# One signal for two sums, in the visits of two graph layers

**Profiler page.** One profiled execution on the slowest core, in us unless ns is written; L12 is line 12 of the kernel. 1 busy time (PEld: TensorE's weight loads), 2 busy tenths in 40 slices (PEclk: granted clock), 3 DMA queues, 4 the chain that ended last, 5 costly groups with the idle time before them and its releaser, 6 DMA issues. The chain is left out here.

```text
span 3670.1 us, 48622 instructions
## 1 busy us (share of the span) xinstructions
PE 2735.8 (75%) x12850; PEld 2175.9 (59%) x12850; DVE 2489.6 (68%) x5847; ACT 1554.9 (42%) x5077; POOL 2221.0 (61%) x2162
## 2 busy tenths in 40 slices
PE   4587676677777744846788788888888664999973
PEld 4344444456666643736666666666666563999962
DVE  6367888889999887566666666666666576444448
ACT  6882000059999841134333333333333242333334
POOL 0477777777777705664577777777777420655520
PEclk8788777789999955968866766667777655999985
DMA  5333333334444324832344444444444633222234
GB/s 156 102 104 99 87 88 88 91 108 114 116 115 113 107 67 94 179 106 84 101 131 133 132 132 132 132 131 133 132 132 131 94 125 123 71 71 72 72 102 150
DMA packets 220767, 408.50 MB, mean 111 GB/s; under 512 B 51598, under 2 KB 134545, under 8 KB 220371
## 3 DMA queue, kind: packets, MB, share of 16 engines
q0 software_dynamic: 102192, 279.12, 28.3%
q1 hardware_dynamic: 118308, 126.27, 11.6%
HBM read 342.96 MB, written 62.28 MB: 110 GB/s over the span
## 5 line engine op out<-in xcount | busy, mean ns | idle before, releaser
L534 POOL DMA_INDIRECT arena<-h_table,arena x1712 | 1740.2, 1016 | 603.9 <-issue 450.2
L548 DVE TENSOR_TENSOR arena<-arena,ps 128x260 f32 (+1 forms) x1712 | 719.3, 420 | 332.2 <-PE ps L1216 129.1
L2206 PE MATMUL ps<-arena 128*128 128x260 f32 x1760 | 701.1, 558 | 180.0 <-DVE arena L548 175.8
L2206 PEld LDWEIGHTS ps<-arena 128*128 128x128 f32 x1760 | 458.1, 279 | 384.9 <-DVE arena L548 222.3
L1216 PE MATMUL ps<-arena 128*128 128x256 f32 x1664 | 507.6, 426 | 181.6 <-DVE arena L884 104.1
L1216 PEld LDWEIGHTS ps<-arena 128*128 128x128 f32 x1664 | 315.5, 209 | 300.4 <-DVE arena L884 198.9
L717 ACT ACTIVATE arena<-arena 128x112 f16<-128x112 f16 x1568 | 444.8, 377 | 19.8 <-DVE arena L983 19.7
L2073 ACT ACTIVATE ps<-arena 128x32 f32<-128x32 f32 x110 | 22.1, 201 | 746.1 <-DVE arena L2129 746.1
L2188 PEld LDWEIGHTS ps<-arena 128*128 128x128 f32 x1760 | 284.7, 246 | 12.1 <-issue 4.5
L884 DVE TENSOR_SCALAR arena<-arena 128x128 f32<-128x128 f32 x832 | 290.6, 350 | 0.4
L2188 PE MATMUL ps<-arena 128*128 x1760 | 273.5, 292 | 4.3 <-issue 4.3
(11 more groups left out here) (520 smaller groups left out, 4303.6 us busy)
## 6 DMA issues: line engine op xcount, KB each, us to landing
arena<-visit_lanes SPq DMA_DIRECT2D x110, 256.0 KB, 3.5
arena<-h_table,arena POOLq DMA_INDIRECT x1712, 2.8
arena<-in_L_ffn_w SPq DMA_DIRECT2D x32, 512.0 KB, 7.2
xn_table<-arena SPq DMA_DIRECT2D x14, 896.0 KB, 4.1
slot_out<-arena SPq DMA_DIRECT2D x21, 512.0 KB, 3.8
arena<-y_rows SPq DMA_DIRECT2D x12, 896.0 KB, 9.4
h_table<-arena SPq DMA_DIRECT2D x7, 924.0 KB, 4.2
h_table<-arena SPq DMA_DIRECT2D x7, 896.0 KB, 4.2
```

The costliest lines, as they stand in the source:

```text
L534: pool.indirect_dma_start(slot[:, 0:width], None, table, bass.IndirectOffsetOnAxis(ap=idx, axis=0)).then_inc(done, 16)
L548: dve.tensor_tensor(to, to, bank(b, width), ALU.add).then_inc(gnn_add, 1)
L2206: pe.matmul(bank(sum_bank(g * U + u), ACC_W), hot[:, g % 3, u, :], rows[r][:, u, 0:ACC_W], start=True, stop=True).then_inc(gnn_ps, 1)
```

**Timings so far.**

| | before |
|---|---|
| time, median of 3 (lowest to highest) | 3674.22 us (3668.93 to 3676.6) |
| profiled execution | 3671.8 us, span 3670.1 us |
| TensorE matmul / weight load busy | 2735.8 / 2175.9 us (75% / 59%) |
| VectorE busy | 2489.6 us (68%) |
| ScalarE busy | 1554.9 us (42%) |
| GpSimd busy | 2221.0 us (61%) |
| line 534, the gathers of all visits, x1712 | 1740.2 us, 1016 ns each |
| line 548, the adds, x1712 | 719.3 us, 420 ns each |
| line 1216, sums of layer 0 (two passes each) | 154 to 1284 us of the span |
| line 2206, sums of layer 1 (two passes each) | 1798 to 2924 us of the span |

**Task.**

```python
xn = _layernorm(x)
# layer 0: weighted sums of source rows by destination; attention with elu(q)+1, elu(k)+1
msgs = edge_val[:, None] * node_features[edge_src]
agg = segment_sum(msgs, edge_dst, num_segments=N_NODES)
gnn0 = relu(agg @ W + b)
context = einsum('bhnd,bhne->bhde', k, v)
D_inv = 1.0 / maximum(einsum('bhnd,bhd->bhn', q, k_sum), 1e-06)
attn = einsum('bhnd,bhde->bhne', q, context) * D_inv[..., None]
# layer 1: sums of rows by source, weighted by a softmax over each node's edges (4 heads)
e = leaky_relu(h_l[row] + h_r[col], 0.2)
msg = softmax_over_row(e)[:, :, None] * h[col]
gnn1 = segment_sum(msg, row, num_segments=n)
```

**Modification.** Of each two sums only the second signals, by two at once. An add waits until its whole pair is summed. The side products of layer 0 and the look-ups of layer 1 but the first lose their semaphores; who read them waits for `gnn_ps` to reach the next pair behind them on TensorE, or drops the wait where an add ahead of it already waited that long. Left out here are the declarations of the semaphores.

```diff
         def add_sums(dve, n, tile, width, b, sums_before, adds_before):

-            dve.wait_ge(gnn_ps, n + (sums_before + 1))
+            dve.wait_ge(gnn_ps, n // 2 * 2 + (sums_before + 2))
             dve.wait_ge(gnn_add, n + adds_before)
             to = acc[:, ds(tile * ACC_W, width)]
...
         SLOTS_FOR_SORT = (GROUPS - 1 - SORT_AT) * U - U
         assert RANK_AT * U + (4 * T * 4 + 2) // 3 <= MID * U
+
+        def behind(g, u):
+            n = g * U + u + 1
+            return (n | 1) + 1

         def sort_op(g, u):
...
                         act.wait_ge(den_done, i + 1)
                         if i >= 2:
-                            act.wait_ge(rden_ps, i - 1)
+                            act.wait_ge(gnn_ps, behind(Q_AT + i, 7))
                         act.copy(rden_w[i % 2].rearrange("p (h f) -> p h f", h=8),
                                  rden[i % 2].unsqueeze(2).to_broadcast([P, 8, D // 8])).then_inc(rden_wide, 1)
                     if g < T:
                         i = g
-                        act.wait_ge(kv_ps, i + 1)
+                        act.wait_ge(gnn_ps, behind(i, 1))
                         if i >= 2:
                             act.wait_ge(k_done, i - 1)
-                            act.wait_ge(c_done, i - 1)
                         exp_relu(bank(4 + i % 2, D))
                         act.copy(v_ring[:, i % 2, :, 0:P], bank(4 + i % 2, D, D).rearrange("p (k n) -> p k n", k=KD)
...
                     if Q_AT <= g < Q_AT + T:
                         i = g - Q_AT
-                        act.wait_ge(q_ps, i + 1)
+                        act.wait_ge(gnn_ps, behind(Q_AT + i, 1))
                         if i >= 2:
                             act.wait_ge(q_done, i - 1)
...
                     if g < T and u == 5:
                         dve.wait_ge(kv_read, g + 1)
-                        if g >= 3:
-                            dve.wait_ge(c_done, g - 2)
                         features(dve, qf[g % 3], g % 2).then_inc(k_done, 1)
                     if g == MID and u == 0:
-                        dve.wait_ge(c_done, T)
                         for j in range(KD):
                             V.add(dve.tensor_tensor(ctx_m[:, j * P:(j + 1) * P],
...
                     if 0 <= i < T:
                         if u == 4:
-                            dve.wait_ge(den_ps, i + 1)
                             V.add(dve.tensor_scalar(rden[i % 2], bank(6, 8), D_MIN, None, ALU.max))
                         if u == 5:
...
                     i = g - Q_AT - 3
                     if 0 <= i < T and u == 1:
-                        dve.wait_ge(rden_ps, i + 1)
                         dve.tensor_tensor(qn[i % 2], qf[i % 3], bank(6, D), ALU.mult).then_inc(qn_done, 1)
                     i = g - Q_AT - 4
                     if 0 <= i < T and u == 2:
-                        dve.wait_ge(mix_ps, i + 1)
                         dve.wait_ge(x_back, (i + 1) * 16)
                         dve.tensor_tensor(tile_of(xres, i), x_ring[i % 3], bank(7, D), ALU.add).then_inc(mix_add, 1)
...
                                          wkvT[:, k * 2 * D:(k + 1) * 2 * D], start=(k == 0), stop=(k == KD - 1))
-                    last.then_inc(kv_ps, 1)

...
                                          v_ring[:, i % 2, k, :], start=False, stop=False, skip_group_check=True)
-                    last.then_inc(c_done, 1)

...
                                              tile_of(xres, i)[:, k * P:(k + 1) * P], start=(k == 0), stop=(k == KD - 1))
-                    last.then_inc(q_ps, 1)

...
                                          start=(k == 0), stop=(k == KD - 1))
-                    last.then_inc(den_ps, 1)

...
                         last = pe.transpose(bank(6, P, k * P), rden_w[i % 2][:, k * P:(k + 1) * P], ident)
-                    last.then_inc(rden_ps, 1)

...
                                          start=(k == 0), stop=(k == KD - 1))
-                    last.then_inc(mix_ps, 1)

...
                         if n >= V0_BANKS:
                             pe.wait_ge(gnn_add, n - V0_BANKS + 1)
-                        pe.matmul(bank(n % V0_BANKS, D), hot_w[:, g % 2, u, :], rows[:, n % RING, :], start=True,
-                                  stop=True).then_inc(gnn_ps, 1)
+                        last = pe.matmul(bank(n % V0_BANKS, D), hot_w[:, g % 2, u, :], rows[:, n % RING, :], start=True,
+                                         stop=True)
+                        if u % 2:
+                            last.then_inc(gnn_ps, 2)
                         side_work(g, u)
                 pe.wait_ge(gnn_ps, NVIS)
...
                 def hot_lanes(g):
                     dve.wait_ge(lane_in[g % 2], g // 2 * 16 + 16)
-                    if g >= 2:
-                        dve.wait_ge(look_ps, g - 1)
                     dve.tensor_scalar(hot_t[g % 2], lanes[g % 2], lane, None, ALU.is_equal).then_inc(hott_done, 1)

...
                     if u == 1:
                         dve.wait_ge(rows_done[r], g // R * (16 * U) + (ROWS_BEFORE[r] + 16 * U))
-                        dve.wait_ge(look_ps, g + 1)
+                        if g == 0:
+                            dve.wait_ge(look_ps, 1)
                         V.add(dve.tensor_tensor(score, look[:, :, 0:GH], rows[r][:, :, D:D + GH], ALU.add))
                     elif u == 2:
...
                         last = pe.matmul(bank(2 + g % 2, LW, u * LW), hot_t[g % 2][:, u * P:(u + 1) * P],
                                          lc[:, ds(tiles[u] * LW, LW)], start=True, stop=True)
-                    last.then_inc(look_ps, 1)
+                    if g == 0:
+                        last.then_inc(look_ps, 1)

                 look_up(0, load_tiles(pe, 0))
...
                             pe.wait_ge(msg_done, g * 2 + (u // HALF_U + 1))
                         pe.wait_ge(gnn_add, g * U + (ADDS_BEFORE + u + 1))
-                        pe.matmul(bank(sum_bank(g * U + u), ACC_W), hot[:, g % 3, u, :], rows[r][:, u, 0:ACC_W],
-                                  start=True, stop=True).then_inc(gnn_ps, 1)
+                        last = pe.matmul(bank(sum_bank(g * U + u), ACC_W), hot[:, g % 3, u, :], rows[r][:, u, 0:ACC_W],
+                                         start=True, stop=True)
+                        if u % 2:
+                            last.then_inc(gnn_ps, 2)


         W_E = KD * F1

```

More of the change, by code:

```diff
@@ L448, in gps_two_layers @@
             sem(n) for n in "ld_w w_ps w_sb xn_done tp_done xt_done h_ps h_sb h_st bias_in".split())
[L449 to L452, removed]
+        (ones_done, kv_read, k_done, c_sb, c_ps, c_back, q_read, q_done, den_done, rden_wide, qn_done, mix_add, x_back
+         ) = (sem(n) for n in "ones_done kv_read k_done c_sb c_ps c_back q_read q_done den_done rden_wide qn_done mix_add "
+              "x_back".split())
         slots_made = sem("slots_made")
```

**Estimate beforehand.** GpSimd's gathers were taken to fill every stretch, with VectorE as full in layer 0 and ScalarE in the sorting stretch. Delays of 16 and 19 us, 24 of these 35 taken, gave likeliest 3698 us, range 3668 to 3728.

**Outcome.** Run time went up by 1.4%.

The changed kernel took 3723.96 us (median of 7 runs, 3710.12 to 3727.92) against 3671.25 us (8 runs, 3668.93 to 3676.6): ratio 1.0136, 95% interval 1.0120 to 1.0151, so 52.7 us slower by the medians. The profiled execution took 3722.62 us, its span is 3720.9 us.

A forecast was written before the change was run, and what follows sets the result against it.

The forecast's parts named there:

- Signals are nearly free: On TensorE, sums follow at the pace of unsignalled products and met waits leave no VectorE gap: next to nothing gained.
- The way to the other side: In the visits, each of 856 signals PE gives up is worth 0.04 us: near 3640 us; faster given 0.16.
- In each stretch the gathers of GpSimd leave little room: Visits: gathers with 0.30 us issue each fill ranking (68 in 100 us), sorting (78) and layer 1 (389 in 500).
- Layer 1 stays: Second layer's visits: no time change, as VectorE waits there for gathered rows, not for sums.
- Ranking stretch: Layer 0: of VectorE's 80 waits for sums, 30 not hidden by register loads grow 0.55 us each: +16 us.
- Sorting stretch: Layer 0: sort product between sums 2 and 3 delays add 0.7, ScalarE 1.2 us, one group in three: 19 us.
- 24 of 35 us, since buffers absorb some: Layer 0's two delays, 16 us ranking and 19 us sorting, counted as 24 us because buffers absorb some.

**Why the prediction came out as it did.**

The kernel became 52.7 us slower (3671.25 to 3723.96 us), about all of it in the sorting half of layer 0 (the second half of its groups), where the time from the first to the last code of the sort went from 499.0 to 550.6 us. Two delays make it, and both come from telling of work later than it is done. The larger one is ScalarE's look at the queries. It now waits for sums 2 and 3 of a group, and in every third group a sort product stands between these that waits for ScalarE's own codes. With the queries' signal put back alone the changed kernel took 3687.79 us, 36.2 us less; with only that sort product moved behind sum 3, and every signal as changed, it took 3689.58 us. The other is the pairs (an even visit's add waits until the next sum is done too): put alone into the kernel before they cost 20.4 us (3689.09 against 3668.67 us). With both undone it took 3665.84 us against 3669.53 us, so there is no third.

The late look without pairs cost 23.5 us. That and the pairs' 20.4 us add up to 43.9 of the 52.7 us; the 9 us between are no more than the intervals of the three kernels allow, so it is not shown that the two make each other worse. The trace shows one place where they meet: late codes make the next sort product late, and where that stands inside a pair, the add waits as well.

The time itself is lost on GpSimd, whose gathers filled the sorting stretch before. In the 450 us from 780 us on they waited 37.6 us for sums where they had waited 4.3, and took 1022 ns each where they had taken 997. With the late look and no pairs they waited 27.5 us and took 1011 ns; with the pairs alone in the kernel before, 4.6 us and 1021 ns; with the pairs and the queries' signal put back, 4.3 us and 1031 ns. So the late look costs gathers waits, and the pairs cost them mostly length. Why the pairs make gathers longer is not shown by a run of its own; the last section has what the trace says.

Point by point:

- *Signals are nearly free, so dropping them gains nothing.* Right. In layer 1, 440 of the 880 signals of the sums and all but one of the 110 of the look-ups went, and the sums took 1125.7 us where they had taken 1126.2. In the Trainium skill, "TensorE: Matmul & The Clock Gate", section "The cost: per-tile semaphore tail", each increment in a burst of small matmuls that share the array is given some 26 ns, and a single one on the last is called safe and cheaper. By that figure, as an estimate, the 549 signals of layer 1 would be worth 14 us. The measurement decides here, and it shows half a microsecond in one execution of each kernel. Layer 1 goes at the pace of GpSimd, whose gathers and their issue take 495.7 of 500 us (378.99 + 389 x 0.30), and not at that of TensorE.
- *The way to the other side: 856 signals at 0.04 us each, 3640 us.* It did not come. The count took the sums alone (416 in layer 0, 440 in layer 1); the side products and look-ups gave up 403 more, and with 354 of these still dropped and both delays undone the kernel gained at most 0.2%.
- *In each stretch the gathers of GpSimd leave little room.* Right, and the sorting stretch paid for it, as told above.
- *Layer 1 stays, since VectorE waits there for rows, not for sums.* The outcome was right: 389 gathers in 500 us before and after. The reason was half right: in 1100 us the adds waited 105.4 us for sums before and 147.6 us after, so the delay came, and it was made up by 43.0 us less waiting for rows.
- *Ranking stretch (the first half of layer 0): VectorE waits 80 times for sums, 30 of these get 0.55 us longer, +16 us.* This step failed. The waits were 102.1 us before and 100.1 us after, 80 times each, and the stretch of keys and values grew by 2.2 us. The delay was there: the adds of visits 4 and 6 of the first 50 groups idled 19.5 us where they had idled 8.1. But those of visit 2 idled 10.0 us less, and from the first add to the 401st the time was 567.1 us where it had been 567.3. The step priced a delay without asking whether VectorE would have waited a little later anyway.
- *Sorting stretch: in one of three groups a sort product between sums 2 and 3 makes the add 0.7 us and ScalarE's look 1.2 us later, 16 x 1.2 = 19 us.* The place and the single wait were right: the look waited 15 times for 18.0 us while the codes were made. The term was mis-sized: the stretch lost 51.6 us. Removing those waits gave back 36.2 us; in the trace, what ScalarE loses there makes later codes, later sort products, later sums and so later gathers. The pairs' own cost, some 20 us, was not in this term at all; it was looked for in the ranking stretch, and with the pairs alone in the kernel before 14.3 of the 20.4 us fell in the time of the codes. The add of visit 2, at which the prediction pointed, hardly waited: its idle time in groups 55 to 102 was 8.7 us before and 0.7 us after.
- *24 of 35 us, since buffers absorb some.* The wrong way round for the sorting stretch, where VectorE, ScalarE and GpSimd were all full: 18.0 us of waits at the look came with about twice that in time. The likeliest value foresaw 24 of the 52.7 us; that the time still lies in the range, near its upper end, is in part luck, as a term too small was joined by one that did not come.

**What to carry to other kernels.**

Here a signal merged into a later one on the same engine gained nothing where it is sent and was paid for where it is awaited. Before merging, look at what stands between the work and the new signal, above all at anything that waits for the very engine that is to be told. A wait that closes such a ring on a full engine can cost more than its own length, here some 30 to 36 us for 18 us seen (23.5 us without the pairs). The longest idle time in a trace can be the far end of such a chain: when the work at which it showed was moved, most of the idle time turned up elsewhere. And the loss is best read on the engine that was full: here GpSimd, whose gathers per 450 us fell from 346 to 315.

**What the runs showed of the hardware that was not expected.**

TensorE's granted clock in the sorting stretch fell with the late look, though its busy time was hardly less: 1.00 from 780 to 1230 us before (352.49 us busy in 2177 instructions), 0.94 after (345.33 us in 1977), 0.95 with the late look and no pairs, 0.99 with pairs and no late look, and 1.00 with neither. Of its two levels 1.00 is the upper (2.4 GHz) and 0.50 the lower (1.2 GHz); a mean of 0.94 over 450 us makes, as an estimate, 54 us at the lower. The kernel after shows one such place, first the timeline and then the window of it:

```profile
896.18 0.90 PE L1134 MATMUL ps<-arena 128*128 128x224 f16 x7 [2.09 <-ACT arena L720]
...
899.37 1.79 PE L1206 MATMUL ps<-arena 128*128 128x256 f32 x4
...
902.59 1.03 PE L1206 MATMUL ps<-arena 128*128 128x256 f32 x4
```

```profile
899.00:901.20 2.20, 2.20 (x10) 1.74 (x9) 1.89 (x5) 1.03 (x4) 1.21 (x1) 0.57 0.20 63
```

Behind a wait of 2.09 us for codes the granted clock fell, and two sums took 1.79 us where two took 1.03 a little later. Not every such wait did that: behind one of 2.07 us before a sort product at 930.13 us the clock stayed at 1.00 from 931 to 936 us, and the add of visit 6 waited 1.88 us all the same. So late codes delay the adds without the slower clock too; how much of the 36.2 us the slower clock adds was not measured apart. The kernels without the late look had it nearly back.

The length of a gather depends on what VectorE does. In the kernel before, one that began 0.29 us into a one-hot of the sort took 1.50 us, and its neighbours 0.94 to 0.96:

```profile
1202.84 0.97 DVE L983 TENSOR_TENSOR arena<-arena 128x784 f16<-128x784 f16 x1
...
1203.13 1.50 POOL L534 DMA_INDIRECT arena<-h_table,arena  x1 [0.30 <-issue]
```

Of the layer's gathers 441 to 800, those that began during a one-hot of the sort (lines 978 and 983) took 1.09 us on average and the others 0.95. With the pairs and the queries' signal put back it was 1.15 and 0.96 us, and 104 of these 360 gathers took over 1 us where 52 had. That fits the pairs' cost: they move VectorE's work against the gathers. No run here tests it apart.
